# The attention and fp8 feed-forward kernel: normalisation and dequantisation moved off VectorE and ScalarE, another quantiser, another order

## The chip, the cores and the metric

The kernel runs on one NeuronCore of a Trainium2 chip. The metric is the device time of one execution in microseconds. The engines are TensorE (PE in the profile, PEld its weight loads), VectorE (DVE), ScalarE (ACT), GpSimd (POOL) and SyncE (SP); each runs its own list of instructions in order and waits for the others on semaphores.

## The reference

Four batches of 256 tokens with 256 channels go through a cross attention and a feed-forward layer, both with a layer norm before and a residual behind. The attention's scores are made from a context of 128 channels:

```python
query = ctx @ Wq.T + bq; key = ctx @ Wk.T + bk
attention = softmax(query @ key.T)           # 256 x 256 for each batch
x = x + layernorm(x) @ attention.T           # over the channels
```

The feed-forward layer has 704 hidden units. Its inputs and weights are rounded row by row to fp8 (e4m3) after a scaling that brings each row's largest magnitude to 448:

```python
def _qlinear(qx, scale_x, scale, W, idx, out_idx=None):
    Wr = W[:, idx]
    w_scale = max(abs(Wr), axis=1) / 448
    qw = fp8(Wr / w_scale)
    return (qx * scale_x @ (qw * w_scale).T * scale)[:, out_idx]
h = layernorm(x); qx, sx, sc = quantize(h)
t = silu(qlinear(qx, sx, sc, w_gate)) * qlinear(qx, sx, sc, w_up)
qt, st, sct = quantize(t)
x = x + qlinear(qt, st, sct, w_down)
```

The hidden units are put in the order of `down_reorder_index` between the two products.

## The kernel before

Everything lies in SBUF with 128 rows. The 1024 tokens are eight tiles of 128 (tile i is half i % 2 of batch i // 2), the 704 hidden units six chunks of up to 128. Each engine's order of work is written out by hand as a list of calls at the end of its block; nothing sorts it at run time.

**Rounding to fp8** is done without an fp8 type: a value v, scaled, is added to a grid (a power of two near |v|, times 2^20) in fp32, which rounds it, and the grid is subtracted again. ScalarE scales (`scale_x`, `scale_up`, `scale_down`, `scale_t`); VectorE makes the grid in two steps in bf16, masking the exponent bits (`exponents`, L769) and applying a floor and a factor (`floor`, L774); GpSimd or VectorE adds the grid (L359 to L375, L396, L838, L805, or L908 as one multiply-add from the unscaled tile); GpSimd subtracts it (`subtract_x`, `subtract_up`, `subtract_down`, `subtract_t`, L403). Scales come from a reduction of |v| to its row maximum, a reciprocal and a factor on VectorE.

**Attention.** Per batch b: scores on TensorE, maximum on VectorE (`score_max`), exponentials on ScalarE, the division by the sum on VectorE (`normalise`, L745, two instructions of 128 x 256), transposition on TensorE, evacuation on ScalarE, the product with x transposed (`attend`), and on VectorE the residual (`residual`, L755) and the statistics of the second layer norm.

**Weights.** Gate and up weights are gathered row by row by GpSimd from DRAM in the order of the index (`gather`, L318). After rounding, ScalarE multiplies by the row maximum (`dequantise`), TensorE transposes in fp32 (`transpose_up`, L1179), and ScalarE and VectorE split the result into two parts (`evac_up`, `split_up`). The down weights are loaded as they are, rounded and transposed on TensorE.

**Tiles.** For tile i: gate and up products on TensorE, silu on ScalarE, `hidden` on VectorE (L873, t = silu(gate) * up), its row maximum (`peak_of_t`, L878), rounding, transposition by chunks on TensorE (`transpose_t`), evacuation, the down product (`down`, L1243, into two PSUM banks in turn), scaling on VectorE (`scale_y`, L940) and the residual addition on GpSimd or VectorE (L414, L945), then the store. The last tile is rounded in two parts. Between the last tiles TensorE runs small products on zeros (`keep_busy`, L1271).

Of the kernel before, what the change touches and what calls it, by code (L numbers as in the profile page):

```python
# [9 lines left out]
U16 = mybir.dt.uint16  # L44
# [9 lines left out]
EXPONENT_BITS = 0x7F80  # L54
HALF_BIT = 0x0040
WARM_UP = 6
KEEP_BUSY = 2


def build(nc, x, x_t, ctx_t, wqk, w_gate_up, w_down, down_idx, out):  # L60
# [6 lines left out]
    KC = -(-I // P)  # L67
    fresh = [min(P, I - P * k) for k in range(KC)]
    IH = I // 2
    HB = B // 2  # L70
    POOL_ADDS = (3, 5,)
    LAST = (T - 1) % 2
# [5 lines left out]
    def part(h):  # L78

        return slice(0, KC // 2 * P) if h == 0 else slice(KC // 2 * P, I)  # L80

    def halfk(h):
        return slice(h * KC // 2, (h + 1) * KC // 2)

    def chunk(k):

        return slice(k * P + fresh[k] - P, k * P + fresh[k])

    with ExitStack() as ctx:
# [17 lines left out]
        identb = sb("identb", [P, P], BF16)  # L107
        minus_half = sb("minus_half", [P, HB * LT])
# [30 lines left out]
        q_x = sb("q_x", [P, B, LT, N], BF16)  # L139
# [7 lines left out]
        q_w = sb("q_w", [P, KC, 2, N], BF16)  # L147
        deq_w = sum_w
# [29 lines left out]
        wT_ps = bank_a[:, 0, :].bitcast(BF16)
        wuT_ps = bank_a[:, 0, :].rearrange("p (c a n) -> p c a n", c=NC, a=2)
        spread_ps = bank_b[:, 0, 0:2 * P].rearrange("p (a n) -> p a n", a=2)  # L180
        scores_ps = [gate_ps[:, n, :].rearrange("p (j n) -> p j n", j=2) for n in range(2)]
        attT_ps = up_ps[:, 0, :].rearrange("p (j n) -> p j n", j=2)
        xm_ps = bank_c[:, 0, :].rearrange("p (j n) -> p j n", j=2)
        qxT_ps = bank_d[:, 0, :].bitcast(BF16)[:, 0:NC * L].rearrange("p (j n) -> p j n", j=2)
        tT_ps = bank_b[:, 0, :].bitcast(BF16)[:, 0:KC * P].rearrange("p (k n) -> p k n", k=KC)
        tT_last_ps = [tT_ps, bank_d[:, 0, :].bitcast(BF16)[:, 0:KC * P].rearrange("p (k n) -> p k n", k=KC)]
        y_ps = [bank_c[:, 0, 0:N], bank_a[:, 0, 0:N]]
# [7 lines left out]
        wup_in = [sem(f"wup_in{k}") for k in range(KC)]  # L195
        wdn_in = sem("wdn_in")
        out_done = sem("out_done")
# [13 lines left out]
        tT_last_ready = sem("tT_last_ready")  # L211
# [7 lines left out]
        scaled_x = sem("scaled_x")  # L219
        qxT_evac = sem("qxT_evac")  # L220
        scaled_d = sem("scaled_d")
        scaled_w = sem("scaled_w")
        deq_done = sem("deq_done")
# [38 lines left out]
        q_x_done = sem("q_x_done")  # L262
        q_w_done = sem("q_w_done")
        q_d_done = sem("q_d_done")

        att_done = [sem(f"att_done{b}") for b in range(B)]
        sum_w_done = [sem(f"sum_w_done{k}") for k in range(KC)]
        out_ready = [sem(f"out_ready{i}") for i in range(T)]
        sum_x_done = [sem(f"sum_x_done{b}") for b in range(B)]
        sum_d_done = [sem(f"sum_d_done{j}") for j in range(NC)]  # L270
        sum_t_done = [sem(f"sum_t_done{i}") for i in range(T)]
        q_t_done = [sem(f"q_t_done{i}") for i in range(T - 1)]
        q_last_done = [sem(f"q_last_done{h}") for h in range(2)]
# [4 lines left out]
        def _(sp):  # L278
            def load_x(b):
                sp.dma_start(x_sb[:, b], x[b].rearrange("(j p) n -> p j n", p=P)).then_inc(x_in[b], 16)  # L280

            sp.dma_start(wqk_sb[:, :], wqk).then_inc(wqk_in, 16)
            sp.dma_start(ctx_sb[:, 0:HB * N], ctx_t[:, 0:HB * N]).then_inc(ctx_in[0], 16)
            load_x(3)
            sp.dma_start(idx_sb[:, :], down_idx).then_inc(idx_in, 16)
            load_x(0)
# [17 lines left out]
        def _(pool):  # L304
# [94 lines left out]
            def subtract_t(i):  # L399
                pool.wait_ge(sum_t_done[i], 1)  # L400
                if i >= 2:
                    pool.wait_ge(tT_ready, i - 1)
# [982 lines left out]
```

## Time and profile before

| | |
|---|---|
| median of three runs | 98.44 us (98.13 to 99.92) |
| the profiled execution, and its span | 95.16 us, 93.3 us |
| busy: TensorE, VectorE, ScalarE, GpSimd | 65.8, 78.0, 55.5, 64.2 us |

An engine's busy time says how long it had an instruction running, waiting for a shared resource inside that instruction included. The span begins with the program's first instruction. Three things are read below: which engine is busy in which stretch, how long one instruction of a kind takes alone and beside others, and what follows on what at the end.

### The profile page before, as it was taken

The numbers are of one execution on the slowest core, as the hardware profiler recorded it, in microseconds if no ns is written. First come the engines' busy times: TensorE is split into PE (matmuls) and PEld (weight loads), VectorE is DVE, ScalarE is ACT, GpSimd is POOL, SyncE is SP. The second block draws the span as 40 slices with busy tenths as digits, with TensorE's granted clock in tenths as the row PEclk, the third lists the DMA queues.
The fourth block names the chain that finished last, engine by engine and source line by source line (L and its number), as shares of the span: only waits on it lengthen the run. The fifth ranks groups of instructions, "written<-read, shape, count | busy, mean of one in ns | idle before, by whom it ended". The sixth has DMA issues, their size and how long they took to land.

```text
span 93.3 us, 1364 instructions
## 1 busy us (share of the span) xinstructions
PE 65.8 (71%) x396; PEld 52.2 (56%) x396; DVE 78.0 (84%) x176; ACT 55.5 (59%) x109; POOL 64.2 (69%) x72
## 2 busy tenths in 40 slices
PE   5994454002916988476858999459999999888660
PEld 5822231001805768265729899358879978784430
DVE  0004789999999769998898999999999999999760
ACT  6022172978262958879999596903973772553320
POOL 4067759968897089939736648799279948925980
PEclk9999999965588589999999999999999999999999
DMA  2999974910000000000000000000000030100043
GB/s 51 261 325 380 368 237 165 332 46 0 0 0 0 0 4 0 7 4 0 0 0 0 0 0 4 0 0 7 0 0 0 0 112 0 63 4 0 0 154 127
DMA packets 3863, 6.18 MB, mean 66 GB/s; under 512 B 528, under 2 KB 2704, under 8 KB 3856
## 3 DMA queue, kind: packets, MB, share of 16 engines
q1 hardware_dynamic: 3376, 4.53, 14.4%
q0 software_dynamic: 480, 1.57, 5.0%
q8 instruction: 3, 0.05, 0.2%
q14 instruction: 4, 0.03, 0.1%
HBM read 5.05 MB, written 1.05 MB: 65 GB/s over the span
## 4 chain that ended last, share of the span: by engine, by line
DVE 36%; PE 22%; issue 14%; ACT 11%; POOL 7%; DMA 5%; SPq 2%; DVEq 0%; POOLq 0%; ACTq 0%
DMA x_sb<-x_dram 5%; PE bank_c L1147 5%; DVE t_sb L873 5%; PE gate_ps L1125 4%; DVE peak_t L878 4%; ACT sum_w L561 3%; DVE grid_t L769 3%; PE gate_ps L1199 3%; PE up_ps L1199 3%; DVE grid_t L774 3%; DVE att L745 3%; DVE peak_w L812 2%; DVE bn L709 2%; DVE grid_d L769 2%; DVE sum_t L908 2%
## 5 line engine op out<-in xcount | busy, mean ns | idle before, releaser
L403 POOL TENSOR_TENSOR q_t<-sum_t,grid_t 128x704 bf16<-128x704 f32 x7 | 11.3, 1611 | 4.5 <-DVE sum_t L908 4.5
L1199 PE MATMUL up_ps<-w_hi,qxT 128*128 128x352 f32 x32 | 10.8, 338 | 2.5 <-DVE t_sb L873 2.2
L1199 PE MATMUL gate_ps<-w_hi,qxT 128*128 128x352 f32 x32 | 10.7, 336 | 1.1 <-ACT qxT L535 1.1
L1199 PE MATMUL gate_ps<-w_lo,qxT 128*128 128x352 f32 x32 | 10.3, 323 | 0.0
L1199 PE MATMUL up_ps<-w_lo,qxT 128*128 128x352 f32 x32 | 10.3, 322 | 0.0
L318 POOL DMA_INDIRECT wup_sb<-w_gate_up_dram,idx_sb x6 | 5.9, 989 | 4.9 <-DMA idx_sb<-down_idx_dram 3.4
L1147 PE MATMUL bank_c<-attT,xT 128*128 128x256 f32 x32 | 8.6, 417 | 0.6 <-DVE x L755 0.6
L709 DVE BATCH_NORM_STATS2 bn<-x_sb 128x6 f32<-128x256 f32 x8 | 2.9, 414 | 7.2 <-DMA x_sb<-x_dram 6.3
L601 ACT ACTIVATE tT<-bank_b 128x768 bf16<-128x768 bf16 x7 | 5.6, 802 | 4.7 <-PE bank_b L1229 3.7
L594 ACT ACTIVATE grid_t<-t_sb,s_t 128x704 bf16<-128x704 f32 x5 | 4.4, 880 | 6.0 <-DVE s_t L765 6.0
L1199 PEld LDWEIGHTS up_ps<-w_hi,qxT 128*128 128x128 f32 x32 | 6.0, 188 | 3.1 <-issue 2.9
L547 ACT ACTIVATE sum_w<-wup_sb,s_w 128x256 f32<-128x256 f32 x12 | 5.2, 497 | 4.2 <-DVE s_w L765 4.2
L1147 PEld LDWEIGHTS bank_c<-attT,xT 128*128 128x128 f32 x32 | 6.6, 214 | 1.9 <-issue 0.8
L585 ACT ACTIVATE act_g<-gate_ps,rowscale 128x704 f32<-128x704 f32 x8 | 6.7, 835 | 1.0 <-PE gate_ps L1199 1.0
L873 DVE TENSOR_TENSOR t_sb<-up_ps,act_g 128x704 f32<-128x704 f32 x8 | 7.1, 884 | 0.2
L745 DVE TENSOR_SCALAR att<-att,rz 128x256 f32<-128x256 f32 x8 | 7.2, 940 | 0.0
L375 POOL TENSOR_TENSOR sum_w<-sum_w,grid_w 128x512 f32<-128x512 f32 x5 | 6.2, 1242 | 1.3 <-DVE grid_w L774 1.3
L878 DVE TENSOR_REDUCE peak_t<-t_sb 128x1 f32<-128x704 f32 x8 | 7.0, 879 | 0.1
L379 POOL TENSOR_TENSOR q_w<-sum_w,grid_w 128x512 bf16<-128x512 f32 x6 | 7.0, 1178 | 0.1
L1199 PEld LDWEIGHTS gate_ps<-w_hi,qxT 128*128 128x128 f32 x32 | 6.0, 188 | 1.6 <-ACT qxT L535 1.3
L1125 PE MATMUL gate_ps<-kT,qT 128*128 128x256 f32 x16 | 6.0, 513 | 0.8 <-ACT qT L495 0.8
L1136 PE MATMUL up_ps<-ident,att 128*128 128x128 f32 x16 | 3.0, 315 | 5.1 <-issue 3.4
(110 smaller groups left out, 205.7 us busy)
## 6 DMA issues: line engine op xcount, KB each, us to landing
x_sb<-x_dram SPq DMA_DIRECT2D x4, 256.0 KB, 3.9
xT<-x_t_dram SPq DMA_DIRECT2D x2, 512.0 KB, 4.2
out_dram<-o_sb SPq DMA_DIRECT2D x8, 128.0 KB, 1.7
wdn_sb<-w_down_dram SPq DMA_DIRECT2D x1, 704.0 KB
ctx_sb<-ctx_t_dram SPq DMA_DIRECT2D x2, 256.0 KB, 2.9
wqk_sb<-wqk_dram SPq DMA_DIRECT2D x1, 129.0 KB, 2.2
wup_sb<-w_gate_up_dram,idx_sb POOLq DMA_INDIRECT x6, 3.7
idx_sb<-down_idx_dram SPq DMA_DIRECT2D x1, 3.0 KB, 2.9
```

The lines of the kernel that those rows point to most:

```text
L318: nc.gpsimd.indirect_dma_start(out=wup_sb[:, k].rearrange("p a n -> p (a n)"), out_offset=None, in_=w_gate_up, in_offset=bass.IndirectOffs ...
L375: nc.gpsimd.tensor_tensor(sum_w[:, k], sum_w[:, k], grid_w[:, k], ALU.add).then_inc(sum_w_done[k], 1)
L379: nc.gpsimd.tensor_tensor(q_w[:, k], sum_w[:, k], grid_w[:, k], ALU.subtract).then_inc(q_w_done, 1)
L403: nc.gpsimd.tensor_tensor(q_t[:, i % 2], sum_t[:, i % 2], grid_t[:, i % 2], ALU.subtract)\
L585: nc.scalar.activation(halves(act_g[:, i % 3]), gate_ps[:, :, 0:IH], ACT.Silu, scale=rowscale[:, i:i + 1]).then_inc(silu_done, 1)
L601: nc.scalar.activation(tT[:, i % 2], tT_ps, ACT.Copy).then_inc(tT_evac, 1)
L745: last = nc.vector.tensor_scalar(att[:, b, j], att[:, b, j], rz[:, b, j:j + 1], 1.0 / N, ALU.mult, ALU.subtract)
L873: nc.vector.tensor_tensor(halves(t_sb[:, i % 2]), up_ps[:, :, 0:IH], halves(act_g[:, i % 3]), ALU.mult).then_inc(t_done, 1)
L878: nc.vector.tensor_reduce(peak_t[:, i:i + 1], t_sb[:, i % 2], AX_X, ALU.max, apply_absolute_value=True).then_inc(peak_t_done, 1)
L1125: last = nc.tensor.matmul(scores_ps[b % 2][:, j], qT[:, b * N + j * P:b * N + (j + 1) * P], kT[:, b * N:(b + 1) * N], start=True, stop=True)
L1147: last = nc.tensor.matmul(xm_ps[:, j], xT[:, b, c, j * P:(j + 1) * P], attT[:, b, c], start=(c == 0), stop=(c == NC - 1))
L1199: last = nc.tensor.matmul(ps[:, h, 0:IH], qxT[:, b, c, j * P:(j + 1) * P].bitcast(F32R), w[:, c, a, h * IH:(h + 1) * IH].bitcast(F32R), st ...
```

## The change

The grid is no longer a power of two: ScalarE takes |v| times the scale in bf16 (`abs_up`, `abs_x`, `abs_t`, `abs_down`), VectorE applies factor and floor in one instruction (`grid`), and one multiply-add from the unscaled value adds the grid (`add_grid`). The grid is subtracted on GpSimd for the weights and for tiles 1 to 6. For x TensorE transposes the sum in fp32 and adds the product of the grid with a negative identity into the same PSUM bank (`turn_x`). For tiles 0 and 7 ScalarE writes the scaled tile and TensorE adds and subtracts the grid (`turn_chunk`). The normalisation of the attention goes to GpSimd, its constant to the evacuation on ScalarE. The dequantisation becomes a product with a diagonal matrix on TensorE (`diag_up`, `turn_up`). The gate and up weights are loaded in order by SyncE; instead the rows of the rounded, transposed down weights are scattered to DRAM by GpSimd and loaded back (`scatter`, `load_down_back`). The down products of tiles 0 to 6 share one PSUM bank, four hidden tiles are held instead of two, and every engine's list is new.

```diff
-            sp.dma_start(wqk_sb[:, :], wqk).then_inc(wqk_in, 16)
-            sp.dma_start(ctx_sb[:, 0:HB * N], ctx_t[:, 0:HB * N]).then_inc(ctx_in[0], 16)
-            load_x(3)
...
+            load_up(0)
+            load_idx()
+            load_ctx(0)
+            load_x(1)
+            load_wqk()
+            load_up(1)
...
+            def load_down_back(k):
+                if k == 0:
+                    sp.wait_ge(scattered, 16 * KC)
+                sp.dma_start(wdnT[:, k], wd_dram[chunk(k), :]).then_inc(wdnT_in, 16)
...
+            def scatter(k):
+                if k == 0:
+                    pool.wait_ge(idx_in, 16)
+                    pool.wait_ge(wdT_evac, NC)
+                rows = slice(0, fresh[k])
+                nc.gpsimd.indirect_dma_start(
+                    out=wd_dram, out_offset=bass.IndirectOffsetOnAxis(ap=idx_sb[rows, k:k + 1], axis=0),
+                    in_=wdT[rows, k], in_offset=None,
+                ).then_inc(scattered, 16)
+            def normalise(b):
+                pool.wait_ge(rz_done, b + 1)
+                for j in range(2):
+                    last = nc.gpsimd.tensor_scalar(att[:, b, j], att[:, b, j], rz[:, b, j:j + 1], 1.0, ALU.mult,
+                                                   ALU.mult)
...
+                nc.gpsimd.tensor_scalar(diag_w[:, k, 0], ident[:, :], peak_w[:, k, 0:1], 1.0, ALU.mult, ALU.mult)
+                nc.gpsimd.tensor_scalar(diag_w[:, k, 1], ident[:, :], peak_w[:, k, 1:2], 1.0, ALU.mult, ALU.mult)\
+                    .then_inc(diag_w_done, 1)
...
+            def subtract_t(i):
+                n = SUBTRACTED.index(i)
+                pool.wait_ge(sum_t_done, SUMMED.index(i) + 1)
+                if n >= 2:
+                    pool.wait_ge(tT_ready, SUBTRACTED[n - 2] + 1)
+                nc.gpsimd.tensor_tensor(q_t[:, n % 2], sum_t[:, i % NT], grid_t[:, i % NT], ALU.subtract)\
+                    .then_inc(q_t_done, 1)
...
-                    last = nc.scalar.activation(sum_w[:, k, a], wup_sb[:, k, a], ACT.Copy, scale=s_w[:, k, a:a + 1])
-                last.then_inc(scaled_w, 1)
+                    last = nc.scalar.activation(grid_w[:, k, a], wup_sb[:, k, a], ACT.Abs, scale=s_w[:, k, a:a + 1])
+                last.then_inc(abs_w_done, 1)
...
+                nc.scalar.activation(grid_t[:, i % NT], t_sb[:, i % NT], ACT.Abs, scale=BIG).then_inc(abs_t_done, 1)
...
-                    last = nc.vector.tensor_scalar(att[:, b, j], att[:, b, j], rz[:, b, j:j + 1], 1.0 / N,
-                                                   ALU.mult, ALU.subtract)
...
-            def exponents(grid, v_bits, name):
-                step(nc.vector.tensor_scalar(grid.bitcast(U16), v_bits, EXPONENT_BITS, HALF_BIT, ALU.bitwise_and,
-                                             ALU.bitwise_or), ("bits", name))
-            def floor(grid, name):
-                after(("bits", name))
-                return nc.vector.tensor_scalar(grid, grid, LEAST, 2.0 ** GRID_SHIFT, ALU.max, ALU.mult)
+            def grid(of, s):
+                return nc.vector.tensor_scalar(of, of, s, LEAST * BIG, ALU.mult, ALU.max)
+            def add_grid(total, v, s, g):
+                return nc.vector.scalar_tensor_tensor(total, v, s, g, ALU.mult, ALU.add)
...
+                        nc.tensor.matmul(to, sum_x[:, b, j, of], ident[:, :], start=True, stop=False,
+                                         is_transpose=True)
+                        last = nc.tensor.matmul(to, grid_x[:, b, j, of], negidentb[:, :], start=False, stop=True)
...
+                        last = nc.tensor.matmul(wuT_ps[k % 2][:, c, a], q_w[:, k, a, c * P:(c + 1) * P],
+                                                diag_w[:, k, a], start=True, stop=True)
...
+            def turn_chunk(i, k):
+                if i in SUBTRACTED:
+                    return nc.tensor.transpose(tT_bf[:, k], q_t[:, SUBTRACTED.index(i) % 2, chunk(k)], identb[:, :])
+                to, of = tT_ps[:, k], chunk(k)
+                nc.tensor.matmul(to, sum_t[:, i % NT, of], ident[:, :], start=True, stop=False, is_transpose=True)
+                if i in SCALED_BY_ACT:
+                    nc.tensor.matmul(to, grid_t[:, i % NT, of], identb[:, :], start=False, stop=False)
+                return nc.tensor.matmul(to, grid_t[:, i % NT, of], negidentb[:, :], start=False, stop=True)
...
+            def down(i):
...
+                    pe.wait_ge(wdnT_in, 16 * KC)
...
+                if i:
+                    pe.wait_ge(y_scaled, i)
```

The start of VectorE's list before; `bn` are layer-norm statistics, `peak_d` and `peak_w` row maxima of the weights:

```order
L709 BN_STATS bn<-x_sb 128x6 x2
L714 BN_AGGR mv<-bn 128x2 x2
L842 TENSOR_REDUCE peak_d<-wdn_sb 128x2
L761 RECIPROCAL rec_d<-peak_d 128x2
L765 TENSOR_SCALAR s_d<-rec_d 128x2
L709 BN_STATS bn<-x_sb 128x6 x4
L714 BN_AGGR mv<-bn 128x2 x2
L769 TENSOR_SCALAR grid_d<-sum_d 128x704
L812 TENSOR_REDUCE peak_w<-wup_sb 128x4
```

and in the changed kernel:

```order
L767 TENSOR_REDUCE peak_w<-wup_sb 128x4
L725 RECIPROCAL rec_w<-peak_w 128x4
L778 TENSOR_SCALAR s_w<-rec_w 128x4
L682 BN_STATS bn<-x_sb 128x6 x2
L733 TENSOR_SCALAR grid_w<-grid_w 128x512
L736 SCALAR_TENSOR_TENSOR sum_w<-wup_sb,s_w,grid_w 128x256 x2
L733 TENSOR_SCALAR grid_w<-grid_w 128x512
L767 TENSOR_REDUCE peak_w<-wup_sb 128x4
L736 SCALAR_TENSOR_TENSOR sum_w<-wup_sb,s_w,grid_w 128x256 x2
```

The list now begins with the gate and up weights, and each chunk has one grid instruction and two multiply-adds.

GpSimd's list of the changed kernel while the attention runs; `att` is the normalisation, `diag_w` the diagonals, `sum_w<-sum_w,grid_w` and `q_d` the subtractions:

```order
L352 TENSOR_SCALAR ve<-mv 128x4
L345 TENSOR_SCALAR att<-att,rz 128x256 x2
L383 TENSOR_TENSOR sum_w<-sum_w,grid_w 128x512
L358 TENSOR_TENSOR rstd<-ve,minus_half 128x4
L345 TENSOR_SCALAR att<-att,rz 128x256 x2
L389 TENSOR_SCALAR diag_w<-ident,peak_w 128x128
L390 TENSOR_SCALAR diag_w<-ident,peak_w 128x128
L383 TENSOR_TENSOR sum_w<-sum_w,grid_w 128x512
L345 TENSOR_SCALAR att<-att,rz 128x256 x2
L395 TENSOR_TENSOR q_d<-sum_d,grid_d 128x704
```

The normalisations stand between the weights' subtractions, in one list with them.

The end of GpSimd's list of the changed kernel; `q_d<-sum_t` are the subtractions of tiles 5 and 6, `x_sb` the residual additions of tiles 2 to 6:

```order
L402 TENSOR_TENSOR q_d<-sum_t,grid_t 128x704 x2
L414 TENSOR_TENSOR x_sb<-y_sb,x 128x256
L409 TENSOR_TENSOR yscale<-rowscale,peak_t 128x1 x3
L414 TENSOR_TENSOR x_sb<-y_sb,x 128x256 x4
L51 UNCONDITIONAL_BRANCH
```

The residual addition of tile 2 now stands behind the subtraction of tile 6.

## Rows read from the trace of the kernel before

**Rows 1.** By stretch: us, busy time (x instructions) per engine, clock, DMA.

```profile
7.30:52.75 45.45, 26.98 (x133) 20.55 (x134) 41.22 (x101) 31.30 (x74) 33.59 (x34) 0.89 0.22 77
52.75:83.66 30.91, 27.76 (x207) 24.68 (x206) 30.44 (x63) 19.16 (x28) 22.14 (x24) 1.00 0.04 14
83.66:93.30 9.64, 5.36 (x45) 3.27 (x43) 6.11 (x14) 2.62 (x5) 5.77 (x6) 1.00 0.20 68
```

**Rows 2.** Timeline, VectorE at the cuts, TensorE at the end.

```profile
52.75 0.88 DVE L873 TENSOR_TENSOR t_sb<-up_ps,act_g 128x704 f32<-128x704 f32 x1
...
82.71 0.95 DVE L908 SCALAR_TENSOR_TENSOR sum_t<-t_sb,s_t,grid_t 128x704 f32<-128x704 f32 x1
...
88.45 0.92 PE L1243 MATMUL bank_c<-wdnT,tT 128*128 128x256 bf16 x6
```

**Rows 3.** Timeline of the start: start, us, engine, line, operation, [idle before].

```profile
4.16 1.96 PE L1116 MATMUL bank_b<-ctx_sb,wqk_sb 128*128 128x512 f32 x2 [0.16 <-DMA ctx_sb<-ctx_t_dram]
...
7.34 0.75 DVE L709 BATCH_NORM_STATS2 bn<-x_sb 128x6 f32<-128x256 f32 x2 [6.32 <-DMA x_sb<-x_dram]
```

**Rows 4.** By stretch, VectorE's line L745 alone (normalisation).

```profile
7.30:52.75 45.45, 7.20 (x8) 0.89 0.22 77
```

**Rows 5.** By stretch, VectorE's line L769 alone (exponent masking).

```profile
7.30:52.75 45.45, 5.13 (x7) 0.89 0.22 77
52.75:83.66 30.91, 5.41 (x10) 1.00 0.04 14
```

**Rows 6.** By stretch, VectorE's line L774 alone (floor).

```profile
7.30:52.75 45.45, 2.50 (x7) 0.89 0.22 77
```

**Rows 7.** VectorE by form: xcount, busy us, mean ns, idle before.

```profile
L774 DVE TENSOR_SCALAR grid_x<-grid_x 128x512 bf16<-128x512 bf16 x4 | 1.1, 286 | 0.0
...
L774 DVE TENSOR_SCALAR grid_t<-grid_t 128x704 bf16<-128x704 bf16 x7 | 4.5, 648 | 0.0
...
L774 DVE TENSOR_SCALAR grid_d<-grid_d 128x704 bf16<-128x704 bf16 x2 | 0.7, 338 | 0.0
...
L908 DVE SCALAR_TENSOR_TENSOR sum_t<-t_sb,s_t,grid_t 128x704 f32<-128x704 f32 x5 | 4.9, 972 | 0.1
...
L755 DVE SCALAR_TENSOR_TENSOR x<-bank_c,rstd,x_sb 128x256 f32<-128x256 f32 x8 | 3.5, 477 | 1.2 <-PE bank_c L1147 1.2
...
L878 DVE TENSOR_REDUCE peak_t<-t_sb 128x1 f32<-128x704 f32 x8 | 7.0, 879 | 0.1
```

**Rows 8.** Timeline, VectorE, then GpSimd (POOL).

```profile
26.30 2.48 DVE L745 TENSOR_SCALAR att<-att,rz 128x256 f32<-128x256 f32 x2
...
40.14 0.60 DVE L745 TENSOR_SCALAR att<-att,rz 128x256 f32<-128x256 f32 x2
...
50.88 0.68 DVE L805 TENSOR_TENSOR sum_x<-sum_x,grid_x 128x512 f32<-128x512 f32 x1
...
79.47 0.73 DVE L945 TENSOR_TENSOR o_sb<-y_sb,x 128x256 f32<-128x256 f32 x1
...
90.79 0.42 DVE L945 TENSOR_TENSOR o_sb<-y_sb,x 128x256 f32<-128x256 f32 x1
...
26.32 2.31 POOL L379 TENSOR_TENSOR q_w<-sum_w,grid_w 128x512 bf16<-128x512 f32 x2
...
78.40 1.53 POOL L396 TENSOR_TENSOR sum_t<-sum_t,grid_t 128x704 f32<-128x704 f32 x1 [0.34 <-DVE grid_t L774]
```

**Rows 9.** GpSimd by line and form.

```profile
L403 POOL TENSOR_TENSOR q_t<-sum_t,grid_t 128x704 bf16<-128x704 f32 x7 | 11.3, 1611 | 4.5 <-DVE sum_t L908 4.5
...
L318 POOL DMA_INDIRECT wup_sb<-w_gate_up_dram,idx_sb x6 | 5.9, 989 | 4.9 <-DMA idx_sb<-down_idx_dram 3.4 <-issue 1.5
...
L414 POOL TENSOR_TENSOR o_sb<-y_sb,x 128x256 f32<-128x256 f32 x6 | 4.6, 782 | 0.1
...
L423 POOL CAST identb<-ident 128x128 bf16<-128x128 f32 x1 | 0.3, 291 | 0.1
```

**Rows 10.** The page's part 6, DMA issues: KB, median us to landing.

```profile
wup_sb<-w_gate_up_dram,idx_sb POOLq DMA_INDIRECT x6, 3.7
```

More of the change, by code:

```diff
@@ L67, in build @@
     KC = -(-I // P)
+    KP = KC // 2
     fresh = [min(P, I - P * k) for k in range(KC)]
+    starts = [P * k + fresh[k] - P for k in range(KC)]
     IH = I // 2
     HB = B // 2
-    POOL_ADDS = (3, 5,)
-    LAST = (T - 1) % 2
+    NT = 4
+    BIG = 2.0 ** GRID_SHIFT
+    LAST = T - 1
+    HALF_CHUNKS = 512 // P
     assert L == N and C == P and LT == 2 and NC == 2 and KC % 2 == 0
@@ new lines, in build @@
+        bank_s, bank_q = bank("bank_s"), bank("bank_q")
+        q_ps = [tT_bank[:, 0, :], up_ps[:, 0, :]]
+        k_ps = [tT_bank[:, 1, :], up_ps[:, 1, :]]
+        score_banks = [gate_ps[:, 0, :], gate_ps[:, 1, :], bank_s[:, 0, :], bank_s[:, 0, :]]
+        scores_ps = [s.rearrange("p (j n) -> p j n", j=2) for s in score_banks]
+        attT_ps = tT_bank[:, 0, :].rearrange("p (j n) -> p j n", j=2)
+        xm_ps = tT_bank[:, 1, :].rearrange("p (j n) -> p j n", j=2)
+        wuT_ps = [up_ps[:, h, :].rearrange("p (c a n) -> p c a n", c=NC, a=2) for h in range(2)]
@@ L194, in build @@
         idx_in = sem("idx_in")
-        wup_in = [sem(f"wup_in{k}") for k in range(KC)]
+        wup_in = [sem(f"wup_in{p}") for p in range(KP)]
         wdn_in = sem("wdn_in")
+        scattered = sem("scattered")
+        wdnT_in = sem("wdnT_in")
         out_done = sem("out_done")
@@ L821, in scales_up, with grids_up, sums_up @@
                 pair = slice(2 * p, 2 * p + 2)
-                scales(rec_w[:, pair], s_w[:, pair], s_w_done, ("w", p))
-            def exponents_up(p):
-                pair = slice(2 * p, 2 * p + 2)
-                dve.wait_ge(scaled_w, 2 * p + 2)
-                exponents(grid_w[:, pair].rearrange("p k a n -> p (k a n)"),
-                          upper_halves(sum_w[:, pair].rearrange("p k a n -> p (k a n)")), ("w", p))
-            def floor_up(p):
-                floor(grid_w[:, 2 * p:2 * p + 2], ("w", p)).then_inc(grid_w_done, 1)
-            def add_grid_up(k):
-                dve.wait_ge(scaled_w, k + 1)
-                dve.wait_ge(grid_w_done, k // 2 + 1)
-                nc.vector.tensor_tensor(sum_w[:, k], sum_w[:, k], grid_w[:, k], ALU.add).then_inc(sum_w_done[k], 1)
+                after(("rec", ("w", p)))
+                nc.vector.tensor_scalar(s_w[:, pair], rec_w[:, pair], FP8_MAX, None, ALU.mult).then_inc(s_w_done, 1)
+            def grids_up(k):
+                dve.wait_ge(abs_w_done, k + 1)
+                step(grid(grid_w[:, k], BIG), ("grid_w", k))
+            def sums_up(k):
+                after(("grid_w", k))
+                for a in range(2):
+                    last = add_grid(sum_w[:, k, a], wup_sb[:, k, a], s_w[:, k, a:a + 1], grid_w[:, k, a])
+                last.then_inc(sum_w_done, 1)
             def peak_of_down():
@@ L905, in add_grid_t, with sum_of_t @@
+            def sum_of_t(i):
                 dve.wait_ge(grid_t_done, i + 1)
[L906 to L915 removed]
@@ L1363 @@
     hidden = idx.shape[0]
-    ends = [min(e, hidden) for e in range(P, hidden + P, P)]
+    padded = np.concatenate([idx, np.zeros(-hidden % P, idx.dtype)])
     arrays = {
```

930 lines of the change are left out of this document (420 added, 510 removed).

## The prediction

> **What bounds the kernel now.** I read three views, in this order. First the busy time by stretches [rows 1]. I cut the span at two instructions of VectorE that both kernels have: the first product of the hidden layer, which starts at 52.75 us, and the end of the sum of tile 6, 82.71 + 0.95 = 83.66 us [rows 2]. That gives stretch A (start to 52.75), B (52.75 to 83.66) and C (83.66 to 93.3, 9.64 us). The reader is to see that VectorE is busy 41.22 of the 45.45 us of A after its first input, and 30.44 of the 30.91 us of B; TensorE, ScalarE and GpSimd have 3 to 19 us free in each. So VectorE bounds A and B, and what the change is worth there is its list of work. In C it is busy 6.11 of 9.64 us: there a chain over four engines decides.
>
> Second the start [rows 3]: VectorE does nothing until a load of x lands at 7.34 us, while TensorE has its own second load at 4.16.
>
> Third the VectorE instructions by line and by neighbour [rows 4 to 8]. The reader is to see what hides in them. Two normalisations side by side take 2.48 us at 26.30, and 0.60 us at 40.14. During the first pair GpSimd runs two subtractions of 1.155 each over the same time. So much of VectorE's busy time is waiting for GpSimd: of the 7.20 us in the eight normalisations, 8 x 0.30 = 2.4 are work and 4.8 are waits. The 704-wide floors show it too, 648 ns in the mean on the intermediate tiles and 338 on the down weights [rows 7].
>
> **The change, stretch A.** Removed from VectorE: the eight normalisations, 7.20 [rows 4]; seven exponent maskings, 5.13 [rows 5]; seven floors, 2.50 [rows 6]; two additions of a grid, 0.7 each by the one that stands in [rows 8]. Sum 16.2.
>
> Added to VectorE: ten grid instructions in bf16 (six of weights, two of x, two of the down weights) and eighteen multiply-adds of two SBUF operands (sixteen 256 wide, two 704 wide). The grids have the floor's shape: 0.29 for 512 and 0.34 for 704 elements [rows 7], so 8 x 0.29 + 2 x 0.34 = 3.0. The grids of the tiles and of the down weights take their factor from a column of SBUF and not from a constant; no row has that in bf16. Bounds: 0.34 as the floor, 0.95 as the 704-wide multiply-add. I take 0.34, because a normalisation has such a factor too and takes 0.30 for 256 fp32 elements, less than the 0.42 of a plain 256-wide addition [rows 8]. The 256-wide multiply-add lies between 972 x 256/704 = 0.35 and 0.48, the same operation with a PSUM operand [rows 7]; I take 0.48: 16 x 0.48 + 2 x 0.95 = 9.6. Sum 12.6. All 28 may wait for GpSimd. Floors waited 0.31 in the mean beside the tiles (648 less 338) and the multiply-adds 0.02 (972 against 0.95 [rows 7, 2]); I take 0.3 for a grid and 0.07 for a multiply-add, 10 x 0.3 + 18 x 0.07 = 4.3. So VectorE's list in A gets 16.2 - 12.6 = 3.6 shorter and 4.3 of waits longer: +0.7. One reduction of x (by its place in the order) moves from A to B, an estimate of 0.7 from a reduction that is 0.88 at 704 [rows 7], which makes it 0.
>
> What shortens A is the start. The first load is now two 256 KB pieces of gate and up weights, and VectorE's first step needs only these. TensorE's second load came at 4.16 [rows 3], so I take 4.1: 3.2 us earlier. The gathers on GpSimd, 0.99 each [rows 9], go; the weights no longer wait for the index. VectorE's idle time of 45.45 - 41.22 = 4.2 us I take down to 2.5, since the weights are work that lies ready from the start. A: 52.75 - 3.2 - 1.7 = 47.8.
>
> The normalisation goes to GpSimd: 0.29 (a 128-wide copy) to 0.78 (a 256-wide addition of two operands) each [rows 9], 0.5 taken, 4 us in all; with twelve diagonal matrices at 0.29 (3.5), and without its additions and the gathers, GpSimd does less in A than its 33.59 us now. It costs nothing as long as each normalised block is ready before TensorE reaches its transposition; if that cover goes, residual(b) on VectorE is late, and everything behind it (rival 2). ScalarE loses twelve dequantisations, which TensorE does by a product with the diagonal: four fp32 products instead of four transpositions, some tenths of a microsecond a block beside a VectorE that is busy.
>
> **Stretch B.** Removed: ten maskings, 5.41 [rows 5]; one residual addition, 0.73 [rows 8]; the reduction of tile 7, 0.88 [rows 7], goes behind the cut. The nine floors become nine grids of the same shapes: 0. Added: four multiply-adds for x, 1.9; one more for the tiles (six instead of five), 0.97; the moved reduction, 0.7; waits 0.4. Net 7.0 - 4.0 = 3.0 less, 27.4 busy. The idle 0.47 I raise to 2.0, since VectorE now runs ahead of the gate and up products. B: 29.4, not 30.91.
>
> **Stretch C.** The subtraction of tile 6 (1.61) and one residual addition (0.78) on GpSimd [rows 9], then the scaling of tile 4, which waits for that addition (0.48, by the nearest of [rows 7]); then the down product of tile 5 (0.92 [rows 2]), the turning of tile 7 in 18 products (an estimate of 1.5, from 0.92 for six of twice the width), the down products of tiles 6 and 7 (1.85), scaling and addition (0.9) and the last store (93.3 less 90.79 + 0.42 [rows 8]: 2.1). Together 10.1. All tiles but the last share one PSUM bank for the down product, which is why scaling and product alternate. C: 10.1, 0.5 longer.
>
> Sum: 47.8 + 29.4 + 10.1 = 87.3 us of span, 6.0 less. The profiled execution took 95.16 us, 1.86 beyond its span; so 89.2. The runs' median is 98.44, 1.0345 times the profiled one; on that scale 92.2.
>
> **The rule that speaks against it.** [Rows 8] have an addition of two SBUF operands on VectorE at 0.73 us beside an addition on GpSimd, and at 0.42 at the end. The Trainium skill (SBUF — State Buffer, section SBUF: two separate sides) says that a VectorE instruction with two SBUF inputs and a GpSimd instruction that reads SBUF exclude each other for their whole length. By that rule the new multiply-adds are exposed as the normalisations were, and the time would be the first rival's. The trace agrees on the normalisations and the addition, and shows little of it on the five 704-wide multiply-adds (972 in the mean).
>
> **The rivals.**
> 1. *VectorE queues behind GpSimd* (slower). It would have 28 multiply-adds of two SBUF operands (eighteen in A, ten in B) where it has five before the cut at 83.66, beside a GpSimd that is busy over half the time with pieces of 1.2 to 1.6 us. Half a piece (0.7) at a share of 0.55 is 0.4 each: 23 x 0.4 = 9.2, where my sum has 1.7; and 0.5 instead of 0.3 for each of twenty grids, 4.0. Span 98.8, time 100.7, 104.1 on the runs' scale. It decides from two thirds of these waits on. For it: the 0.73 row. Against it: the 972 row.
> 2. *The cover of A goes.* GpSimd's in-order list holds diagonals, subtractions, normalisations and roots; one late block stops TensorE, then VectorE. VectorE's idle time stays 4.2 and the first load gains only 1.5: span 90.7, 95.8 on the runs' scale.
> 3. *The down weights come late.* They now go through DRAM: six scatters on GpSimd (0.99 each to issue [rows 9], and a landing, 3.7 for the gathers [rows 10]), then six loads. From the last subtraction of a weight to the last load I count an estimate of 18 to 21 us, and about the same to TensorE's first down product. If they are 5 us late, VectorE's slack of some 1.5 covers part: span 90.8, 95.9.
> 4. *The grid with a factor from SBUF takes 0.95*: ten x 0.6 = 6.0, span 93.3, 98.4: no change.
>
> That the change does not do what it says I give no chance: the order has six subtractions of tiles on GpSimd, and the two grid products on TensorE for tiles 0 and 7.
>
> **Chances and numbers.** Forecast 0.56 (its own range 89 to 95.5), rival 1 0.14, rival 2 0.13, rival 3 0.10, rival 4 0.07. A measurement of this kernel tells 2% from no change, 96.5 to 100.4. Faster: 0.56 and half of rivals 2 and 3, 0.67. Slower: rival 1, 0.14. Within 2%: the rest, 0.19. The likeliest time is 92.2; the range runs from 88.5 (most waits gone) to 99.5, which leaves out most of rival 1.
>
> **What would show it.** Start: VectorE's first reduction near 4.1 us. A: the first hidden product at 46 to 49. Waits: 256-wide multiply-adds near 480 ns; over 700 is rival 1. Grids of tiles near 340 to 650 ns; 950 without GpSimd beside them is rival 4. Rival 3 would be TensorE waiting for a load before its first down product, rival 2 VectorE waiting for TensorE before a residual. C about 10 us. The prediction is wrong if VectorE's idle time, not its list, grows by more than 4 us.

## The result and the profile after

The changed kernel takes 84.04 us in the median of ten executions (83.14 to 86.27), the kernel before 98.53 beside it (96.69 to 101.15). The ratio is 0.858, with a 95% interval from 0.849 to 0.866: 14% faster. The forecast was 92.2, with a range from 88.5 to 99.5. The executions of these two kernels spread over 3 to 8 us in one series, so ratios are taken between the faster groups alone.

The profile after was taken in an execution of 85.51 us. First its page: the span, busy time, then from the slices TensorE, VectorE, GpSimd and the granted clock, and the chain of waits by engine.

```profile
span 83.7 us, 1401 instructions
PE 68.0 (81%) x430; PEld 54.7 (65%) x430; DVE 66.6 (80%) x169; ACT 51.2 (61%) x97; POOL 49.5 (59%) x80
...
PE   4906959938995978969967899999999999886950
DVE  1078734499999999999999949999997999986260
...
POOL 5033565043958945994289887808186463789430
PEclk9999999999999999999999999999999999999999
...
PE 44%; DVE 23%; POOL 11%; issue 8%; DMA 5%; ACT 3%; SPq 3%; DVEq 0%; POOLq 0%; ACTq 0%
```

VectorE's busy time has gone from 78.0 to 66.6 us, and TensorE, not VectorE (36% before), now has the largest share of the chain. The same three stretches, cut at the same two instructions as [rows 1]:

```profile
4.10:46.40 42.30, 32.21 (x162) 23.64 (x162) 36.49 (x103) 26.76 (x61) 26.03 (x40) 1.00 0.30 106
46.40:73.56 27.16, 26.87 (x202) 24.36 (x202) 25.24 (x54) 19.17 (x30) 16.60 (x23) 1.00 0.12 37
73.56:83.70 10.14, 6.05 (x55) 4.03 (x55) 4.69 (x10) 3.82 (x6) 5.55 (x9) 1.00 0.23 78
```

A ends at 46.40, not at 52.75. B takes 27.16 instead of 30.91, and in it TensorE is busy 26.87: the bound has moved there. C takes 10.14 instead of 9.64. VectorE is busy 4.7 us less in A and 5.2 less in B.

VectorE by form (count, busy us, mean ns, idle before) shows where that came from; the rows answer to [rows 7]:

```profile
L736 DVE SCALAR_TENSOR_TENSOR sum_t<-t_sb,s_t,grid_t 128x704 f32<-128x704 f32 x6 | 5.7, 942 | 0.0
L736 DVE SCALAR_TENSOR_TENSOR sum_w<-wup_sb,s_w,grid_w 128x256 f32<-128x256 f32 x12 | 5.2, 474 | 0.1
...
L733 DVE TENSOR_SCALAR grid_t<-grid_t,s_t 128x704 bf16<-128x704 bf16 x8 | 3.5, 449 | 0.0
...
L733 DVE TENSOR_SCALAR grid_w<-grid_w 128x512 bf16<-128x512 bf16 x6 | 3.0, 502 | 0.0
...
L733 DVE TENSOR_SCALAR grid_x<-grid_x 128x512 bf16<-128x512 bf16 x4 | 1.1, 285 | 0.1
```

The multiply-adds take their price and hardly a wait. Of the six grids of weights, five take about 0.285 us and one takes 1.60, beside a subtraction of GpSimd (start and us, from the timeline):

```profile
28.13 1.60 DVE L733 TENSOR_SCALAR grid_w<-grid_w 128x512 bf16<-128x512 bf16 x1
...
28.06 1.52 POOL L395 TENSOR_TENSOR q_d<-sum_d,grid_d 128x704 bf16<-128x704 f32 x1
```

So two questions go to the experiments: which forms of VectorE wait for GpSimd at all, and what their waits were worth in either kernel.

### The profile page after: what moved, and what is told of

Read it like the earlier page. It is cut to its first block, busy times and chain, and to the rows that moved or that the text cites. A ratio compares the mean times of both kernels' runs of the same rounds, so it can differ in the third digit from the quotient of the medians.

```text
span 83.7 us, 1401 instructions
## 1 busy us (share of the span) xinstructions
PE 68.0 (81%) x430; PEld 54.7 (65%) x430; DVE 66.6 (80%) x169; ACT 51.2 (61%) x97; POOL 49.5 (59%) x80
## 4 chain that ended last, share of the span: by engine, by line
PE 44%; DVE 23%; POOL 11%; issue 8%; DMA 5%; ACT 3%; SPq 3%; DVEq 0%; POOLq 0%; ACTq 0%
PE gate_ps L1125 10%; PE up_ps L1125 10%; DMA wqk_sb<-wqk_dram 5%; PE gate_ps L1032 4%; PE bank_s L1186 4%; DVE sum_w L736 3%; PE tT_ps L1021 2%; DVE bn L682 2%; PE tT_ps L1060 2%; DVE grid_w L733 2%; POOL rstd L358 2%; DVE neg_max L706 2%; PE tT_ps L1015 2%; PE up_ps L1021 2%; DVE x L719 2%
## 5 line engine op out<-in xcount | busy, mean ns | idle before, releaser
L402 POOL TENSOR_TENSOR q_d<-sum_t,grid_t 128x704 bf16<-128x704 f32 x6 | 9.4, 1562 | 9.5 <-DVE sum_t L736 7.7
L1105 PE MATMUL up_ps<-diag_w,sum_w 128*128 128x128 f32 x48 | 6.7, 282 | 2.5 <-DVE w_lo L815 2.3
L1105 PEld LDWEIGHTS up_ps<-diag_w,sum_w 128*128 128x128 f32 x48 | 5.9, 191 | 3.8 <-issue 3.5
L335 POOL DMA_INDIRECT wd_scatter<-wdT,idx_sb x6 | 6.4, 1060 | 2.8 <-ACT wdT L541 1.7
L587 ACT ACTIVATE tT<-tT_ps 128x768 bf16<-128x768 bf16 (+1 forms) x7 | 5.7, 807 | 3.6 <-PE tT_ps L1151 2.6
L1060 PE MATMUL tT_ps<-attT,xT 128*128 128x256 f32 x32 | 7.6, 382 | 0.2 <-DVE x L719 0.2
L1186 PE MATMUL bank_s<-wdnT,tT 128*128 128x256 bf16 (+1 forms) x42 | 6.4, 273 | 1.2 <-DVE y_sb L862 1.2
L536 ACT ACTIVATE grid_w<-wup_sb,s_w 128x256 bf16<-128x256 f32 x12 | 5.2, 500 | 3.6 <-DVE s_w L778 3.6
L572 ACT ACTIVATE grid_t<-t_sb 128x704 bf16<-128x704 f32 x8 | 6.3, 785 | 1.3 <-DVE t_sb L827 1.3
L1060 PEld LDWEIGHTS tT_ps<-attT,xT 128*128 128x128 f32 x32 | 5.8, 190 | 0.9 <-issue 0.3
```

Of the source, the lines that this page charges most:

```text
L335: nc.gpsimd.indirect_dma_start(out=wd_dram, out_offset=bass.IndirectOffsetOnAxis(ap=idx_sb[rows, k:k + 1], axis=0), in_=wdT[rows, k], in_o ...
L402: nc.gpsimd.tensor_tensor(q_t[:, n % 2], sum_t[:, i % NT], grid_t[:, i % NT], ALU.subtract)\
L572: nc.scalar.activation(grid_t[:, i % NT], t_sb[:, i % NT], ACT.Abs, scale=BIG).then_inc(abs_t_done, 1)
L587: nc.scalar.activation(tT[:, i % 2], src, ACT.Copy).then_inc(tT_evac, 1)
L1060: last = nc.tensor.matmul(xm_ps[:, j], xT[:, b, c, j * P:(j + 1) * P], attT[:, b, c], start=(c == 0), stop=(c == NC - 1))
L1105: last = nc.tensor.matmul(wuT_ps[k % 2][:, c, a], q_w[:, k, a, c * P:(c + 1) * P], diag_w[:, k, a], start=True, stop=True)
```

## The experiments

### What waits for what: the forms side by side

The copy of x to the output stands in for the kernel; each phase is one form of VectorE, with or without one of GpSimd:

```
works = [(normalised, 12), (masked, 12), (grid_const, 12), (grid_column, 12), (multiply_add, 10), (added, 6), (peaks, 5)]
for w, n in works: phases.append(((w, n), None))
for w, n in works: phases.append(((w, n), (subtract, 5)))
for w, n in works: phases.append(((w, n), (scale, 12)))
```

> Not the kernel: it copies x to the output and, beside that, VectorE runs six forms of the two kernels and a reduction, first with GpSimd idle, then beside GpSimd's subtractions of 512 columns, then beside its multiplications by a column of 256. Theory W: normalisation, masking and the bf16 grids take 0.25 to 0.4 us alone and over 0.6 in the mean beside the subtractions, since they stand until a piece of GpSimd's has ended; multiply-adds and reductions take the same beside GpSimd as alone, within 5%. The rule weighed in the prediction (two inputs in SBUF exclude each other): multiply-adds and additions, too, take well over their 0.45 and 0.7 us beside GpSimd, about a piece of 1.2 us more for each that starts late.

The timeline (start, us) has the normalisations (L50), the multiply-adds (L71) and the reductions (L82), each alone and then beside five subtractions of GpSimd:

```profile
23.71 3.24 DVE L50 TENSOR_SCALAR scaled_to<-v,factor 128x256 f32<-128x256 f32 x12 [2.83 <-POOL p_to L97]
...
36.86 4.05 DVE L71 SCALAR_TENSOR_TENSOR sum_to<-v,factor,g 128x256 f32<-128x256 f32 x10
...
44.82 4.06 DVE L82 TENSOR_REDUCE peak_to<-v 128x1 f32<-128x704 f32 x5
48.97 5.78 POOL L87 TENSOR_TENSOR p_to<-pv,pg 128x512 f32<-128x512 f32 x5 [4.09 <-DVE peak_to L82]
48.99 7.75 DVE L50 TENSOR_SCALAR scaled_to<-v,factor 128x256 f32<-128x256 f32 x12
...
80.73 6.32 POOL L87 TENSOR_TENSOR p_to<-pv,pg 128x512 f32<-128x512 f32 x5 [2.47 <-DVE grid_to L66]
80.75 8.55 DVE L71 SCALAR_TENSOR_TENSOR sum_to<-v,factor,g 128x256 f32<-128x256 f32 x10
...
98.02 4.06 DVE L82 TENSOR_REDUCE peak_to<-v 128x1 f32<-128x704 f32 x5
```

Ten multiply-adds take 4.05 us alone and 8.55 beside GpSimd; the 4.5 more are most of the 5.6 us that five subtractions take at 1.12 each. Normalisations grow in the same way (3.24 to 7.75), and so do maskings (3.12 to 7.92), grids (3.84 to 8.35) and additions (3.70 to 8.51). The reductions stay at 4.06. Beside twelve of GpSimd's multiplications by a column, the form that the normalisation now has there, the multiply-adds take 6.04 and the normalisations 5.67, the reductions again 4.06. So theory W, which had the multiply-adds not wait, falls. For multiply-adds and additions the rule that the prediction weighed (the Trainium skill, SBUF — State Buffer, section SBUF: two separate sides) holds here: two inputs in SBUF on VectorE and a running piece of GpSimd exclude each other. Two inputs are not the whole condition, though: the maskings read one tensor and constants, and wait as well, while the reductions read one tensor and do not. What parts these two forms no run here shows. The changed kernel's multiply-adds must then have kept clear of GpSimd.

### GpSimd taken out of both kernels

In each kernel GpSimd's additions and subtractions of grids are cut to 8 columns (one of them here), and the buffers that they would have filled are set to a constant at the start:

```diff
-nc.gpsimd.tensor_tensor(q_d[:, j], sum_d[:, j], grid_d[:, j], ALU.subtract)
+nc.gpsimd.tensor_tensor(q_d[:, j, 0:8], sum_d[:, j, 0:8], grid_d[:, j, 0:8], ALU.subtract)
...
+nc.vector.memset(q_d[:, :, :], 1.0)
```

> The kernel before, with GpSimd's additions and subtractions of grids (weights, down weights, x, tiles) cut to 8 columns each, so that GpSimd is nearly always free; the numbers that it would have written are left out. Theory Q (in the kernel before, VectorE spends 12 to 16 us waiting for GpSimd's pieces, by the means of its forms against their lowest; the change is worth what it takes of that): VectorE's busy time falls from 78 to 62 to 66 us and the time from 98 to 83 to 88. Rival L (the shorter list, the earlier start and the clock make the gain, the waits are small): busy 72 or more, time 92 to 96.

It took 83.73 us in the median (82.67 to 85.66), as theory Q has it. Its page's busy time, and VectorE's normalisations and floors by form:

```profile
PE 62.8 (78%) x396; PEld 51.0 (63%) x396; DVE 69.6 (86%) x178; ACT 55.0 (68%) x109; POOL 30.6 (38%) x73
...
L746 DVE TENSOR_SCALAR att<-att,rz 128x256 f32<-128x256 f32 x8 | 2.4, 346 | 0.0
...
L775 DVE TENSOR_SCALAR grid_t<-grid_t 128x704 bf16<-128x704 bf16 x7 | 2.9, 419 | 0.0
```

Of the 69.6 us, 3.85 are the two constants. So VectorE's own work in the kernel before is 65.7, and 78.0 less 65.7 = 12.3 us were waits for these pieces. The normalisation falls from a mean of 0.94 us to 0.35, the floor from 0.65 [rows 7] to 0.42.

> The changed kernel with GpSimd's subtractions of grids cut to 8 columns in the same way. Theory Q: little waiting is left in it; VectorE's busy time falls from 66.6 by 1.5 to 3 us, and the time from 84 by 0 to 2, since TensorE is busy 26.9 of the 27.2 us of the second stretch. Rival R (the forecast's waits of 4.3 us in the first stretch and 2.6 in the second are there, and something else made up for them): busy falls by 6 or more, and the time by 3 or more.

83.38 us in the median (81.50 to 84.81), against 84.04. VectorE is busy 66.0, of which 1.2 are the constant: 64.8, so 1.8 us of waits for the subtractions are left in the changed kernel. Rival R falls. Without GpSimd's pieces the two kernels lie close together (the fastest executions 82.67 and 81.50), and in the kernel before, too, TensorE is then busy 27.6 of the 28.5 us of the second stretch. That does not split the 14.7 us which it gave the kernel before into VectorE's waits and GpSimd's own lateness; both go together.

### One part undone: the normalisation back on VectorE

```diff
-                    last = nc.gpsimd.tensor_scalar(att[:, b, j], att[:, b, j], rz[:, b, j:j + 1], 1.0, ALU.mult,
+                    last = nc.vector.tensor_scalar(att[:, b, j], att[:, b, j], rz[:, b, j:j + 1], 1.0, ALU.mult,
...
             reciprocal_of_z(0)
+            normalise(0)
```

> The changed kernel with one part undone: the eight normalisations are VectorE's again, each pair behind the reciprocal of its sum, and GpSimd has eight instructions less. Theory W: they wait for GpSimd as in the kernel before, 0.9 us each, so VectorE's list in the first stretch gets 5 to 7 us longer, and the time is 88 to 90 us instead of 84. Rival (the waits came from how full GpSimd was, and it is emptier now): 0.3 to 0.45 us each, 2.4 to 3.6 in all, of which 1 to 2 lie in VectorE's idle time: 85 to 86.5.

88.65 us (86.97 to 89.49), 4.6 more in the median and 3.8 more between the fastest executions (83.14 in the changed kernel). The four pairs on its timeline:

```profile
17.45 0.62 DVE L705 TENSOR_SCALAR att<-att,rz 128x256 f32<-128x256 f32 x2
...
22.14 0.62 DVE L705 TENSOR_SCALAR att<-att,rz 128x256 f32<-128x256 f32 x2
...
28.00 1.98 DVE L705 TENSOR_SCALAR att<-att,rz 128x256 f32<-128x256 f32 x2
...
33.85 1.54 DVE L705 TENSOR_SCALAR att<-att,rz 128x256 f32<-128x256 f32 x2
```

Two pairs take 0.62 and two take 1.5 to 2.0, like the two pairs of [rows 8], so neither figure fits all of them: the price depends on what GpSimd is doing at that moment. It stands idle beside the first pair, and runs subtractions from 26.52 to 29.83 beside the third. The time is theory W's, but by 4.8 us of normalisations, not by 7.2; VectorE's busy time rises from 66.6 to 70.6, less than the 5 to 7 us expected.

### One place of the order changed

```diff
             grids_up(3)
+            sums_up(3)
             peak_of_up(2)
...
             bn_stats1(3)
-            sums_up(3)
             sum_down(0)
```

> The changed kernel with one place of VectorE's order changed: the two multiply-adds of the fourth chunk of weights stand directly behind its grid instead of seven steps later, beside GpSimd's subtraction of the third chunk. Theory O (which instructions stand beside each other decides: those of VectorE with two inputs in SBUF wait for a running piece of GpSimd, and the change's order keeps them apart): the two take over 1.3 us together instead of 0.86, or GpSimd's subtraction takes over 1.5 instead of 1.16, and the time rises by 0 to 1 us. Rival (multiply-adds do not wait in this kernel): both at their price, and no change of time.

85.88 us (84.44 to 87.14), from moving two instructions: 1.8 more than the changed kernel in the median, 1.3 between the fastest executions. VectorE and GpSimd on its timeline:

```profile
20.49 1.68 DVE L736 SCALAR_TENSOR_TENSOR sum_w<-wup_sb,s_w,grid_w 128x256 f32<-128x256 f32 x2
...
25.13 1.11 DVE L778 TENSOR_SCALAR s_w<-rec_w 128x4 f32<-128x4 f32 x1
...
20.34 1.16 POOL L383 TENSOR_TENSOR sum_w<-sum_w,grid_w 128x512 f32<-128x512 f32 x1 [1.69 <-DVE sum_w L736]
...
25.07 1.15 POOL L383 TENSOR_TENSOR sum_w<-sum_w,grid_w 128x512 f32<-128x512 f32 x1
```

The two multiply-adds begin 0.15 us behind GpSimd's subtraction and take 1.68 us. Later a factor of four columns, 0.17 by itself, begins 0.06 us behind the next subtraction and takes 1.11. In the changed kernel VectorE runs a reduction of weights (1.21 us) in the first of these places, and the subtraction passes unnoticed:

```profile
20.24 1.21 DVE L767 TENSOR_REDUCE peak_w<-wup_sb 128x4 f32<-128x1024 f32 x1
...
20.21 1.16 POOL L383 TENSOR_TENSOR sum_w<-sum_w,grid_w 128x512 f32<-128x512 f32 x1 [1.69 <-DVE sum_w L736]
```

Theory O holds in its mechanism: which instructions stand side by side decides. The two waits come to 0.8 + 0.9 us, and the first hidden product starts at 48.06 instead of 46.40. The time rose by more than the 0 to 1 us expected, since a second wait came with the first.

### The spread of the kernel before, and its clock

> The kernel before, unchanged, for the spread of its executions. Theory C (the clock): its executions are slower than the profiled one (95.16 us) because TensorE stays longer at its lower level in the first half; then the slower ones have the lower mean clock, from 0.945 at 95 us down to about 0.90 at 99 to 101. Theory W (VectorE's waits for GpSimd decide, not the clock): times between 96 and 101 with one mean clock of about 0.945 throughout.

98.62 us in the median (96.59 to 99.73), with mean clocks of 0.853 to 0.911. All lie below the 0.945 of the profiled execution, but the fastest is not the one with the highest clock (96.59 at 0.885). In the kernel with products on zeros, TensorE is kept at work where it stood idle:

```diff
             project_q(1)
+            hold(18)
             transpose_down(0)
+            hold(5)
             transpose_att(0)
             scores(2)
+            hold(9)
             transpose_att(1)
```

> The kernel before with 32 products on zeros in the first half, where TensorE stands idle: 18 behind the second projection of the queries, 5 behind the first transposition of the down weights, 9 behind the scores of batch 2, into a bank that nothing uses by then. Theory C: the clock stays at the upper level (mean over 0.98) and the time falls from 98.5 to about 95, the profiled execution's, or below. Theory W: VectorE bounds the first half whatever TensorE's clock: 98.5 less at most 1 us, also where the mean clock rises.

The granted clock in the slices of the page, first of the kernel before in this series, then with these products:

```profile
PEclk9999999975555599999999999995899999999997
```

```profile
PEclk9999999999999999999999999965999999999997
```

The dip behind the first fifth is gone, and the median is 96.16 us, beside 97.64 of the kernel before in the same series. But the best executions are no faster, 95.1 to 95.5 where the kernel before has one of 94.9. So the clock does not bound the kernel before at its best; whether it makes its slower executions stays open between the two theories. The record speaks for a link: of the kernel before's 34 executions beside these experiments the three fastest (94.7 to 94.9) have the highest mean clock, 0.927, and the slowest (102.65) has the lowest, 0.841. Which of the two is the cause isn't shown. If it is the clock, then of the 14.5 us between the two kernels about 3 are its part (an estimate: 98.53 less the 95.2 of the faster executions with these products).

### The changed kernel's start, and its tail

> The changed kernel, unchanged, for the spread of its executions (83.1 to 86.3 us so far). Theory S (its executions differ by when TensorE's first products reach the upper level): an execution of 84.5 us or less has projections of 1.0 us among its first four, where the 85.51 us one had 1.9 in all but the last, and its first hidden product comes 1 to 2.5 us before 46.4; from there on both take the same time within 0.3. Rival: the first stretch is the same and the difference lies behind it.

84.62 us in the median (82.71 to 85.43). Its profile, of 84.19 us, has the first hidden product at 45.1 instead of 46.40 and a span of 82.4 instead of 83.7, so all of the 1.3 us lie ahead of that product, as theory S has it. The attention's weights landed 1.0 later in it (7.98 instead of 7.01), but its third projection took 1.02 us and not 1.91.

```diff
-WARM_UP = 6
+WARM_UP = 14
```

> The changed kernel with 14 products on zeros at TensorE's start instead of 6, to bridge the 3.0 us until the attention's weights land at 7.0 us. Theory S (the forecast left out of the first stretch that TensorE is late: its first projections take 1.92 each where 1.02 is the price at the upper level, and VectorE waits 2.6 and 1.2 us for the scores): the projections take 1.0 and the scores 1.1, VectorE's first score maximum starts at 11 to 12 instead of 13.7, and the time falls by 1 to 2.5 us. Rival: VectorE has other work ready, so its first hidden product comes no earlier, time within 0.5.

82.02 us (81.35 to 84.38), 2.0 less. First TensorE's first projections and VectorE's first score maximum in the changed kernel, then with 14 products:

```profile
7.01 2.07 PE L1021 MATMUL tT_ps<-ctx_sb,wqk_sb 128*128 128x512 f32 x2 [3.02 <-DMA wqk_sb<-wqk_dram]
8.87 1.91 PE L1015 MATMUL tT_ps<-ctx_sb,wqk_sb 128*128 128x512 f32 x2
...
13.73 0.69 DVE L706 TENSOR_REDUCE neg_max<-gate_ps 128x2 f32<-128x512 f32 x1 [2.56 <-PE gate_ps L1032]
```

```profile
7.83 1.12 PE L1021 MATMUL tT_ps<-ctx_sb,wqk_sb 128*128 128x512 f32 x2 [1.65 <-DMA wqk_sb<-wqk_dram]
8.79 1.02 PE L1015 MATMUL tT_ps<-ctx_sb,wqk_sb 128*128 128x512 f32 x2
...
11.82 0.69 DVE L706 TENSOR_REDUCE neg_max<-gate_ps 128x2 f32<-128x512 f32 x1 [0.37 <-PE gate_ps L1032]
```

The weights land 0.8 us later in this execution, and the first scores are ready 1.9 earlier. The last two kernels add an earlier load of these weights and a second bank for the down products:

```diff
             load_up(0)
-            load_idx()
+            load_wqk()
             load_ctx(0)
             load_x(1)
-            load_wqk()
             load_up(1)
             load_ctx(1)
+            load_idx()
```

```diff
-        y_ps = [bank_s[:, 0, 0:N]] * LAST + [bank_q[:, 0, 0:N]]
+        y_ps = [(bank_q if i % 2 else bank_s)[:, 0, 0:N] for i in range(T)]
```

> The changed kernel with the 14 starting products and the attention's weights loaded second instead of fifth (the index six places later). Theory S (the first stretch waits for the attention's weights, then for the scores): they land 1 to 1.5 us earlier, and the time falls from 82.0 to 80.5 to 81.5. Rival: the loads share one rate, so x and the weights of the feed-forward layer land as much later, and the time stays at 82 within 0.5.

82.65 us (81.25 to 83.25): nothing gained. The time is the rival's, but not for its reason: x lands no later (6.97 us, where it landed at 7.47). The projections begin at 5.97 us instead of 7.83, but the first hidden product comes at 43.3, where it came at 43.2. The gain is lost between them. TensorE stands idle for 2.55 us, and from 15.0 to 18.4 us its granted clock is 0.52; the eight products at 16.79 take 1.76 us instead of 1.06, and VectorE waits for the third scores:

```profile
14.95 1.20 PE L1115 MATMUL bank_s<-ident,peak_d 128*128 128x128 f32 x4 [2.55 <-DVE peak_d L792]
...
19.46 0.69 DVE L706 TENSOR_REDUCE neg_max<-bank_s 128x2 f32<-128x512 f32 x1 [1.11 <-PE bank_s L1032]
```

The other executions fit: the fastest (81.25) has a mean clock of 0.993, the other five 0.973 to 0.979.

> The changed kernel with the 14 starting products and the down products in two banks in turn, as in the kernel before, instead of one. Theory B (in the last stretch products and scalings wait for each other in the one bank): 0.3 to 1 us less than 82.0. Rival: the scalings wait for GpSimd's residual additions, which free the buffers that they write, so nothing changes.

81.52 us (81.23 to 82.02), 0.5 less in the median than with the starting products alone. That lies within theory B's 0.3 to 1, but the profiles do not bear it out: from the end of the sum of tile 6 on this kernel takes 9.96 us, where the one with a single bank takes 10.17. So the second bank gave 0.2 us there. The other 0.9 us between these two profiles lie ahead of the first hidden product, and begin with the attention's weights, which landed at 6.93 instead of 7.83. The rival is half right: the scaling of tile 4 now waits 0.81 us for a residual addition of GpSimd.

> The changed kernel with the 14 starting products, the early load of the attention's weights and the two banks. Theories S and B together: 79.5 to 81.2 us. The rivals: 82 within 0.5.

81.28 us (81.03 to 81.73), with a ratio of 0.855 (0.848 to 0.862) to the two fastest executions of the kernel before in this series (94.88 and 95.49; its median was 97.67). It is the fastest kernel here: 2.8 us less than the changed kernel's 84.04, and all its executions lie below the latter's fastest, 82.71. Against the two banks without the early load (81.52) the early load adds nothing that can be told from the spread. Here TensorE's idle time is 2.07 us, the products behind it keep their shorter times, and the last stretch takes 9.93 us.

## Why the prediction was wrong

The miss is 92.2 - 84.04 = 8.2 us. The sum of the stretches was 89.2 - 85.51 = 3.7 too long against the profiled execution; the scaling to the median added 3.0; and the profiled execution lies 1.5 above its kernel's median. The direction was right and the size was not.

**The start: right.** VectorE's first step came at 4.10 us, where 4.1 was forecast and [rows 3] have 7.34.

**Stretch A: two wrong terms that nearly cancel.** The list was right in its instructions and nearly in its prices (a multiply-add 0.47 to 0.48 for 256 columns, two in a row 0.87; 0.94 for 704; grids 0.285). The step that failed is the waits for GpSimd: 4.3 us by 0.3 for each grid and 0.07 for each multiply-add. They were the rates of the kernel before, carried over to another order. In the whole changed kernel the waits for subtractions are 1.8 us, and 1.3 of them are one grid (1.60 instead of 0.285). In A the ten grids and eighteen multiply-adds took 13.3 us, where the sum has 12.6 + 4.3. The factors of the scales lost waits too, which the sum leaves out: 2.3 us in A before and 1.1 after. So VectorE was busy 36.5 in A, where the sum has 41.2. Against that its idle time, which I lowered to 2.5, is 42.30 - 36.49 = 5.8: the earlier start meets a TensorE that is late with the scores (waits of 2.56 and 1.23). A came out 1.4 us shorter than forecast.

**Stretch B: the same step.** Nine floors for nine grids at a cost of 0 kept the floors' waits in the sum. In B the floors took 5.08 us and the grids 3.23, so this term should have been -1.9. The floor of a tile had 0.65 in the mean and the grid of a tile 0.45, seven of eight within 0.02 of 0.40. VectorE was busy 25.2 instead of 27.4, and its idle 1.9 is the 2.0 of the forecast. B is 2.2 shorter, and near what TensorE's 26.9 allows.

**Stretch C: right**, 10.14 for 10.1.

**The scale: failed.** I multiplied by 1.0345, the median of the runs over the profiled execution, as if every part of the kernel were slower in the same proportion. The profiled execution of before was a favourable one (95.16, with the timed ones mostly from 96.6 to 101), that of the changed kernel an unfavourable one. In the latter the spread lies in the start, as the two profiles show; where it lies in the kernel before stays open.

**The rivals.** Rival 1 named the right mechanism and the wrong amount: the side-by-side run has it in full, and two instructions moved brought part of it back for 1.3 to 1.8 us. It did not decide because the changed order puts reductions, statistics and instructions with a PSUM operand beside GpSimd's pieces. A scaling from PSUM in the changed kernel keeps its usual 0.48 us inside a subtraction:

```profile
68.26 0.48 DVE L862 SCALAR_TENSOR_TENSOR y_sb<-bank_s,yscale,down_scale 128x256 f32<-128x256 f32 x1 [0.18 <-PE bank_s L1186]
...
67.61 1.54 POOL L402 TENSOR_TENSOR q_d<-sum_t,grid_t 128x704 bf16<-128x704 f32 x1 [1.85 <-PE tT_ps L1151]
```

What I read as evidence for short waits, the 972 ns of the five 704-wide multiply-adds, came from their place too, not from the form. Four of the five began while GpSimd stood idle, as here, where its next subtraction waits for this very sum; the fifth, at 63.05 beside a subtraction of x, took 1.06:

```profile
75.22 0.95 DVE L908 SCALAR_TENSOR_TENSOR sum_t<-t_sb,s_t,grid_t 128x704 f32<-128x704 f32 x1
...
76.25 1.80 POOL L403 TENSOR_TENSOR q_t<-sum_t,grid_t 128x704 bf16<-128x704 f32 x1 [1.32 <-DVE sum_t L908]
```

Rival 2 did not come: VectorE's idle time before the residuals is 0.1 us. Neither did rival 3: the first down product starts at 60.84 with no load named as its releaser. The margin was small: the last of the six loads was issued at 58.1 and took up to 2.0 us to land. Rival 4 is refuted by the grids with a factor from SBUF, 0.40 us.

## What to carry to other kernels

When an engine's busy time holds waits for another engine, price each instruction alone (its lowest duration) and count the waits by what stands beside it in the new order, not by the old mean. A kernel with the other engine's pieces cut to a few columns tells in one run what such waits and the other engine's own lateness are worth together. Put what was not held up here, reductions and instructions with an operand in PSUM, beside the other engine's long pieces.

## What the hardware showed that I had not expected

- The exclusion also takes the smallest instructions: a factor of four columns took 1.11 us instead of 0.17. And GpSimd pays as well: a subtraction that came 0.16 us behind a VectorE multiply-add took 1.79 instead of 1.16:

```profile
25.22 0.94 DVE L736 SCALAR_TENSOR_TENSOR sum_d<-wdn_sb,s_d,grid_d 128x704 f32<-128x704 f32 x1
...
25.38 1.79 POOL L383 TENSOR_TENSOR sum_w<-sum_w,grid_w 128x512 f32<-128x512 f32 x1 [1.29 <-DVE sum_w L736]
```

- A granted clock of 1.00 does not say that a product takes its shorter time. Between 7 and 15 us of the changed kernel three projections take 1.9 to 2.1 us, twice the 1.02 that the same product takes at 16.53, while the clock reads 1.00 throughout. TensorE had stood idle for 3.0 us before the first of them; with the 14 products, which cut this to 1.65 us, they take 1.0 to 1.1.
